# LayerNorm transposes on TensorE in place of DMA transposes, and final statistics taken in the last chunk

### What is the reference?

```python
# x: (8, 2048, 1024) float32, one row of 2048 tokens per core
def attn(x, w_lhs, w_rhs):
    scores = einsum('nsd,ntd->nst', x * w_lhs, x * w_rhs)
    return einsum('nst,ntd->nsd', softmax(scores, axis=2), x)

def ffn(x):                       # 8 experts, top 2, hidden 1024; shared hidden 4096
    xf = x.reshape(-1, 1024)
    shared = silu(xf @ shared_w1.T) * (xf @ shared_w2.T) @ shared_w3.T
    scores = sigmoid(xf @ router_w.T)
    gates = scores * top2_mask(scores + expert_bias)
    h1, h2 = split(einsum('td,ehd->teh', xf, w12), 2, axis=-1)
    routed = einsum('teh,edh->td', silu(h1) * h2 * gates[:, :, None], w3)
    return shared + routed        # every expert is computed for every token

x = x + layernorm(attn(layernorm(x), w_lhs, w_rhs))
x = x + layernorm(ffn(layernorm(x)))
```

### What does the change do?

Both sets of DMA transposes, issued by ScalarE, become transposes on TensorE into two small PSUM tiles, each evicted by a copy on VectorE. The first product of the scores waits for afm, and only the product with negb waits for negb. The sums and the sums of squares of the final LayerNorm are taken for each accumulator right behind its last accumulation, in the last chunk of a pass, and no longer together behind the pass.

```diff
--- before.py
+++ after.py
@@ -193,7 +193,7 @@
              "s_trd s_v s_sc s_x2w s_s1 s_ev s_ev2 s_s2 "
              "s_acc s_gb s_gbe s_ot s_dbg s_cg s_gh "
              "s_x0 s_x1 s_xr0 s_xr1 s_sp0 s_sp1 s_x2r0 s_x2r1 "
-             "s_out0 s_out1 s_gr0 s_gr1 s_ntB s_nt0 s_nt1 s_nt2").split()
+             "s_out0 s_out1 s_gr0 s_gr1").split()
     S = {n: mksem(n) for n in names}
     s_w = [S["s_wA"], S["s_wB"]]
     s_f = [S["s_fA"], S["s_fB"]]
@@ -203,7 +203,6 @@
     s_x2rP = [S["s_x2r0"], S["s_x2r1"]]
     s_outP = [S["s_out0"], S["s_out1"]]
     s_grP = [S["s_gr0"], S["s_gr1"]]
-    s_ntP = [S["s_nt0"], S["s_nt1"], S["s_nt2"]]
     cnt = {n: 0 for n in names}
     _sem_name = {id(S[n]): n for n in names}
 
@@ -343,15 +342,24 @@
             n1_tm[i][:], x_r[i % 2][:], stats["m_ln1"][:, i:i + 1],
             stats["r_ln1"][:, i:i + 1], ALU.subtract, ALU.mult).then_inc(S["s_v"], 1))
         apply_v.append(av)
-        W("scalar", S["s_v"], av)
+        W("tensor", S["s_v"], av)
+        if i == 0:
+            W("tensor", S["s_c"], c_all)
+            W("tensor", S["s_cg"], cg_all)
         for c in range(NCD):
-            inc(S["s_ntB"], 16)
-            E("scalar", lambda e, i=i, c=c: e.dma_start_transpose(
-                out=n1_fm[c][:, i * P:(i + 1) * P],
-                in_=n1_tm[i][:, c * P:(c + 1) * P]).then_inc(S["s_ntB"], 16))
-        tr_after_tile.append(cur(S["s_ntB"]))
-
-    W("vector", S["s_ntB"], cur(S["s_ntB"]))
+            k = i * NCD + c
+            if k >= 2:
+                W("tensor", S["s_trd"], k - 1)
+            tv = inc(S["s_tr"])
+            E("tensor", lambda e, i=i, c=c, k=k: e.transpose(
+                ntrB[k % 2][:], n1_tm[i][:, c * P:(c + 1) * P], idnb[:]).then_inc(S["s_tr"], 1))
+            W("vector", S["s_tr"], tv)
+            dv = inc(S["s_trd"])
+            E("vector", lambda e, i=i, c=c, k=k: e.tensor_copy(
+                n1_fm[c][:, i * P:(i + 1) * P], ntrB[k % 2][:]).then_inc(S["s_trd"], 1))
+        tr_after_tile.append(cur(S["s_trd"]))
+
+    E("vector", lambda e: e.drain())
     afm_last = None
     for c in range(NCD):
         afm_last = inc(S["s_v"])
@@ -416,15 +424,22 @@
 
     def emit_ntr_one():
         gi, n2v = ntr_pending.pop(0)
-        W("scalar", S["s_v"], n2v)
-        r = gi % 3
+        W("tensor", S["s_v"], n2v)
         for c in range(NCD):
-            inc(s_ntP[r], 16)
-            E("scalar", lambda e, gi=gi, c=c: e.dma_start_transpose(
-                out=n2_fm[c][:, gi * P:(gi + 1) * P],
-                in_=n2tm[gi % 3][:, c * P:(c + 1) * P]).then_inc(s_ntP[gi % 3], 16))
-        ntr_tr_done[gi] = (r, cur(s_ntP[r]))
-        gi_tr.append(None)
+            kc = ntr_kc[0]
+            ntr_kc[0] += 1
+            if kc >= 2:
+                W("tensor", S["s_trd"], cur(S["s_trd"]) - 1)
+            tv = inc(S["s_tr"])
+            E("tensor", lambda e, gi=gi, c=c, kc=kc: e.transpose(
+                ntrC[kc % 2][:], n2tm[gi % 3][:, c * P:(c + 1) * P],
+                idnb[:]).then_inc(S["s_tr"], 1))
+            W("vector", S["s_tr"], tv)
+            dv = inc(S["s_trd"])
+            E("vector", lambda e, gi=gi, c=c, kc=kc: e.tensor_copy(
+                n2_fm[c][:, gi * P:(gi + 1) * P], ntrC[kc % 2][:]).then_inc(S["s_trd"], 1))
+        ntr_tr_done[gi] = cur(S["s_tr"])
+        gi_tr.append(cur(S["s_trd"]))
 
     def emit_ST(b):
         q0 = b * QB
@@ -432,7 +447,7 @@
         for it in range(NT):
             k = b * NT + it
             if b == 0 and it == 0:
-                W("tensor", S["s_v"], negb_v)
+                W("tensor", S["s_v"], afm_last)
             if k >= 2:
                 W("tensor", S["s_exp"], k - 1)
             for c in range(NCD):
@@ -440,6 +455,8 @@
                     stp[k % 2][:], a_fm[c][:, it * P:(it + 1) * P],
                     n1_fm[c][:, q0:q0 + QB], start=(c == 0), stop=False,
                     skip_group_check=True))
+            if b == 0 and it == 0:
+                W("tensor", S["s_v"], negb_v)
             stv = inc(S["s_st"])
             E("tensor", lambda e, q0=q0, k=k, v=stv: e.matmul(
                 stp[k % 2][:], onesb[0:1, :], negb_row[:, q0:q0 + QB],
@@ -506,8 +523,7 @@
             W("scalar", S["s_x2w"], x2v)
             ln_stats(x2t[gi % 2][:], gi, "ln2")
             if gi >= 3:
-                r, vv3 = ntr_tr_done[gi - 3]
-                W("vector", s_ntP[r], vv3)
+                W("vector", S["s_tr"], ntr_tr_done[gi - 3])
             n2v = inc(S["s_v"])
             E("vector", lambda e, gi=gi, v=n2v: e.tensor_scalar(
                 n2tm[gi % 3][:], x2t[gi % 2][:], stats["m_ln2"][:, gi:gi + 1],
@@ -530,17 +546,12 @@
 
     while ntr_pending:
         emit_ntr_one()
-    n2_all_tot = (cur(S["s_nt0"]), cur(S["s_nt1"]), cur(S["s_nt2"]))
-
-    def wait_n2_all(eng):
-        for r in range(3):
-            W(eng, s_ntP[r], n2_all_tot[r])
     n2_all_v = cur(S["s_trd"])
     sp_all = (cur(S["s_sp0"]), cur(S["s_sp1"]))
     all_exp_done = exp_done_at_block[-1]
 
     if debug:
-        wait_n2_all("gpsimd")
+        W("gpsimd", S["s_trd"], n2_all_v)
         for c in range(NCD):
             dma("gpsimd", dbg["dbg_n2fm"].rearrange("(c p) t -> c p t", p=P)[c, :, :],
                 n2_fm[c][:], S["s_dbg"])
@@ -553,7 +564,7 @@
     load_table(TBL_SIG)
     for qb in range(NS5):
         if qb == 0:
-            wait_n2_all("tensor")
+            W("tensor", S["s_trd"], n2_all_v)
         for c in range(NCD):
             last = c == NCD - 1
             stv = inc(S["s_st"]) if last else None
@@ -762,6 +773,9 @@
                     else:
                         E("vector", lambda e, tt=tt, ai=ai, v=av: e.tensor_add(
                             acc[ai][:], acc[ai][:], outp[tt][:]).then_inc(S["s_acc"], 1), drain=True)
+                    if ci_ % NCHUNK_P == NCHUNK_P - 1:
+                        acc_tile_ready[(ci_ // NCHUNK_P, ai)] = av
+                        emit_stats_pre(ci_ // NCHUNK_P, ai)
 
         for ck in range(NCHUNK_P):
             ci = pss * NCHUNK_P + ck
@@ -868,6 +882,22 @@
             W("tensor", S["s_ev2"], pev2)
             emit_s2_fix(p)
 
+    acc_tile_ready = {}
+    stats_pre_done = set()
+
+    def emit_stats_pre(pss, ii):
+        si = pss * NACC + ii
+        stats_pre_done.add((pss, ii))
+        rdy_v = acc_tile_ready[(pss, ii)]
+        W("vector", S["s_acc"], rdy_v)
+        W("scalar", S["s_acc"], rdy_v)
+        E("vector", lambda e, ii=ii, si=si: e.reduce_sum(
+            stats["s_lnf"][:, si:si + 1], acc[ii][:], axis=AX), drain=True)
+        sv = inc(S["s_sc"])
+        E("scalar", lambda e, ii=ii, si=si, v=sv: e.activation(
+            sqscr[:], acc[ii][:], ACT.Square,
+            accum_out=stats["ss_lnf"][:, si:si + 1]).then_inc(S["s_sc"], 1))
+
     def emit_phase_e_stats(pss):
         load_table(TBL_LNEXP)
         if pss == 0:
@@ -878,17 +908,10 @@
             for i in range(NACC):
                 dma("gpsimd", dbg["dbg_acc"].rearrange("(n p) d -> n p d", p=P)[i, :, :],
                     acc[i][:], S["s_dbg"])
-        W("vector", S["s_acc"], acc_done_pass[pss])
-        W("scalar", S["s_acc"], acc_done_pass[pss])
         c0 = pss * NACC
         for ii in range(NACC):
-            si = c0 + ii
-            E("vector", lambda e, ii=ii, si=si: e.reduce_sum(
-                stats["s_lnf"][:, si:si + 1], acc[ii][:], axis=AX), drain=True)
-            sv = inc(S["s_sc"])
-            E("scalar", lambda e, ii=ii, si=si, v=sv: e.activation(
-                sqscr[:], acc[ii][:], ACT.Square,
-                accum_out=stats["ss_lnf"][:, si:si + 1]).then_inc(S["s_sc"], 1))
+            if (pss, ii) not in stats_pre_done:
+                emit_stats_pre(pss, ii)
         W("vector", S["s_sc"], cur(S["s_sc"]))
         sl = slice(c0, c0 + NACC)
         E("vector", lambda e, sl=sl: e.tensor_scalar(
```

### What did one profiled run look like?

The page is one execution under the profiler, slowest core; times in us unless marked ns, Lnnn a source line. Parts: engine busy times, 40 slices in busy tenths (PEclk is TensorE's granted clock), DMA queues, the critical chain, the costliest instruction groups (busy, mean ns, idle before and its releaser), DMA issues.

```text
span 3200.8 us, 47323 instructions; the slowest of 8 cores (3153.5 to 3200.8 us)
## 1 busy us (share of the span) xinstructions
PE 2385.7 (75%) x16647; PEld 1639.5 (51%) x16930; DVE 1059.3 (33%) x2007; ACT 440.6 (14%) x1048; POOL 242.8 (8%) x462
## 2 busy tenths in 40 slices
PE   0003965741789999899898995899998998998992
PEld 0000322210466766666666664567666666666661
DVE  3002123132322223444444334322234334334344
ACT  2000221211111111111111112111111111111111
POOL 0000000101011011111101111011110011111000
PEclk9999977876999999999999998999999999999996
DMA  6310011536023344443224444344422344432303
GB/s 165 86 21 7 7 53 46 93 84 126 2 42 55 64 80 80 80 80 62 41 58 80 80 80 89 90 86 80 80 57 38 66 80 80 80 59 40 62 1 105
DMA packets 121689, 213.17 MB, mean 67 GB/s; under 512 B 51497, under 2 KB 51818, under 8 KB 121450
## 3 DMA queue, kind: packets, MB, share of 16 engines
q0 software_dynamic: 65952, 151.11, 25.5%
q1 hardware_dynamic: 14546, 50.61, 5.0%
q10 hardware_dynamic: 40960, 8.42, 1.4%
HBM read 335.91 MB, written 16.84 MB: 110 GB/s over the span
## 4 chain that ended last, share of the span: by engine, by line
PE 61%; DVE 15%; ACTq 13%; issue 4%; DMA 3%; ACT 3%; DVEq 1%; SPq 0%; POOL 0%; POOLq 0%
PE h1p L814 19%; PE h1p L824 18%; PE outp L744 18%; DVE acc L763 7%; ACTq L423 5%; ACTq L349 4%; PE stp L439 4%; ACTq L987 3%; DMA x2r<-x2s 2%; PE gatesp L799 1%; ACT s1t L836 1%; DMA xr<-x 1%; DVE Gt L848 1%; DVE t2t L844 1%; DVE Gt L853 1%
## 5 line engine op out<-in xcount | busy, mean ns | idle before, releaser
L836 ACT ACTIVATE s1t<-h1p 128x256 f32<-128x256 f32 x768 | 295.8, 385 | 2004.6 <-PE h1p L824 2004.2
L844 DVE TENSOR_TENSOR t2t<-h1p,gb 128x256 f32<-128x256 f32 x512 | 217.2, 424 | 842.6 <-ACT s1t L836 769.0
L814 PE MATMUL h1p<-n2fm,sAw 128*128 128x256 bf16 x3072 | 405.2, 276 | 44.6 <-DVE Gt L853 44.5
L744 PE MATMUL outp<-sBw,Gt 128*128 128x512 bf16 x1408 | 367.6, 380 | 94.1 <-DVE acc L763 85.3
L744 PE MATMUL outp<-sAw,Gt 128*128 128x512 bf16 x1408 | 370.5, 382 | 87.5 <-DVE acc L763 76.0
L824 PE MATMUL h1p<-n2fm,sAw 128*128 128x256 bf16 x3072 | 404.6, 275 | 0.0
L814 PE MATMUL h1p<-n2fm,sBw 128*128 128x256 bf16 x3072 | 400.2, 273 | 0.0
L824 PE MATMUL h1p<-n2fm,sBw 128*128 128x256 bf16 x3072 | 398.3, 273 | 0.0
L814 PEld LDWEIGHTS h1p<-n2fm,sAw 128*128 128x128 bf16 x3072 | 299.0, 99 | 166.2 <-issue 61.2
L814 PEld LDWEIGHTS h1p<-n2fm,sBw 128*128 128x128 bf16 x3072 | 298.8, 98 | 121.1 <-issue 11.7
L824 PEld LDWEIGHTS h1p<-n2fm,sAw 128*128 128x128 bf16 x3072 | 303.8, 99 | 38.0
(11 more groups left out here) (97 smaller groups left out, 995.8 us busy)
## 6 DMA issues: line engine op xcount, KB each, us to landing
sAw<-w12t POOLq DMA_DIRECT2D x64, 512.0 KB, 12.8
sBw<-w12t POOLq DMA_DIRECT2D x64, 512.0 KB, 11.8
xr<-x SPq DMA_DIRECT2D x48, 512.0 KB, 4.5
sAw<-w3t POOLq DMA_DIRECT2D x64, 256.0 KB, 22.7
sBw<-w3t POOLq DMA_DIRECT2D x64, 256.0 KB, 22.4
x2s<-x2t SPq DMA_DIRECT2D x16, 512.0 KB, 5.7
sAw<-w1t POOLq DMA_DIRECT2D x32, 256.0 KB, 11.2
sAw<-w2t POOLq DMA_DIRECT2D x32, 256.0 KB, 12.2
```

Of the source, the lines that this page charges most:

```text
L744: inst = e.matmul(outp[tt][:, half * 512:(half + 1) * 512], Gt[jj_ % 3][:, tt * P:(tt + 1) * P], w3t_[j_][:, half * 512:(half + 1) * 512], ...
L814: E("tensor", lambda e, c=c, j=j, jj=jj, tok0=tok0, w12_t=w12_t: e.matmul(h1p[jj % 2][:, 0:TBLK], w12_t[c][:, j * P:(j + 1) * P], n2_fm[c] ...
L836: E("scalar", lambda e, jj=jj, v=evv: e.activation(s1t[jj % 2][:], h1p[jj % 2][:, 0:TBLK], ACT.Silu).then_inc(S["s_ev"], 1))
L844: E("vector", lambda e, jj=jj, tb=tb: e.tensor_mul(t2t[jj % 2][:], h1p[jj % 2][:, TBLK:2 * TBLK], gate_b[tb % 2][:]), drain=True)
```

### What were the times without the change?

| | |
|---|---|
| time, two runs | 3200.41 and 3544.59 us (median 3372.5) |
| time of the profiled execution | 3202.62 us |
| its span, slowest core (core 0) | 3200.8 us |
| spans of all cores | 3153.5 to 3200.8 us |
| granted TensorE clock, mean, core 0 | 0.945 |
| TensorE matmuls (PE) busy | 2385.7 us (75%) |
| VectorE (DVE) busy | 1059.3 us (33%) |
| ScalarE (ACT) busy | 440.6 us (14%) |
| GpSimd (POOL) busy | 242.8 us (8%) |

### Did it help?

New time over old: 0.9203, so faster.

The changed kernel takes 2943.7 us (median of 11 runs) for about 3200 us before: a ratio of 0.9203 with a 95% interval of 0.9185 to 0.9222. In some runs of either kernel a die runs at a lower clock and takes longer; the ratios leave those out, so 2943.7 us is not held against the median of 3372.5 us. The profiled execution's span is 2939.5 us, and all cores lie between 2929.2 and 2939.5 us, where before they lay between 3153.5 and 3200.8 us.

The account below looks back on a forecast made before the run. Up to the first expert matmul, ScalarE's queue of 256 DMA transposes with drains was taken as the bound, not TensorE. Sum: 3203 - 135 (first stretch) - 130 (attention) + 3 (early statistics) = 2941 us; predicted 2940 us, range 2870 to 3030.

Parts of the forecast that it names:

- The first stretch gains 193 - 58 = 135 us.: Up to the first expert matmul: 193 us of DMA transposes leave the path, 58 us of TensorE transposes and VectorE evictions come in.
- A round of transpose and eviction: Both stretches: one TensorE transpose, its VectorE eviction (0.29 us) and the handoff take 0.45 us, so 58 us in either stretch.
- the reload of x: First stretch: at 4.41 us it about covers the 0.81 us apply and 3.6 us of rounds a tile.
- VectorE's own chain of 10.6 us plus 3.6 us of evictions: Attention tile: 9.2 us from Square to end of n2tm, 1.4 us ahead of it, plus 3.6 us of evictions.
- 202 - 58 - 14 = 130 us: Attention stretch gain: 202 us of DMA transposes off, less 58 us of new rounds and 14 us given back for TensorE.
- the 14 us for TensorE at its lower clock: Attention stretch: 14 us given back because TensorE may run its products at the lower granted clock and come last.
- The forecast's own tile: Attention stretch: a tile paced by VectorE's chain, 9.2 us and 1.4 us, plus 3.6 us of evictions.
- The early sums and squares of the final LayerNorm: Last chunks of both passes and tail: about 7 us off the tail, about 10 us of stalls added, net +3 us.
- The way to slower: Both stretches: rounds of 1.7 us cost 41 us more, with 25 us of stalls the kernel ends at 3269 us; slower 0.02.

### Why was the prediction right?

The forecast was 2940 us, range 2870 to 3030; the kernel takes 2943.7 us, from about 3200 us. Main cause of the measured outcome: 256 DMA transposes of 128x128 blocks went through ScalarE's queue one after another at 1.58 us each (1.11 us issue, 0.41 us drain and two gaps of 0.03 us, on the cores that ended last), 202 us in the first stretch (61.4 to 263.4 us), where little else ran, and 202 us in the attention stretch ahead of the Square on which VectorE's LayerNorm waits. With the transposes on TensorE a block costs 0.35 to 0.37 us. With TensorE transposes of the first LayerNorm alone the kernel took 3054 us, with those of the second alone 3081 us, and the two savings add up to that of both.

- "The first stretch gains 193 - 58 = 135 us." It gained 140.5 us (afm, the first work behind the stretch, starts at 125.3 us for 265.8 us on core 0). The DMA transposes held 202 us and not 193 us. A round of transpose and eviction was put at 0.45 us and took 0.37 us: an eviction of 128x128 takes 0.22 us, estimated at 0.29 us, and the transpose itself 0.26 us. One step failed: the reload of x, at 4.41 us a tile, was to pace the stretch and to cover the rounds. It did not; VectorE and TensorE paced it in turn, at 3.92 us a tile, 0.96 us of it for writing n1tm. The Trainium skill, VectorE: DVE Perf Modes, section "The three transpose paths", gives 390 ns on TensorE and 1309 ns by DMA for a 128x128 bf16 block. The Trainium skill, VectorE: DVE Perf Modes, section "Rules for kernel authors", says to take TensorE where a PSUM destination will do. By that rule, the trace agrees on the choice: DMA transposes issued with no drain between them came every 1.29 us; on TensorE the block took 0.26 us. The Trainium skill, TensorE: Matmul & The Clock Gate, section "Part 4: PE-mode transpose", gives about 390 ns for a transpose in isolation and about 275 ns inside a kernel. The trace's 0.26 us is near the latter.
- In the attention stretch the Square was to be free of the eight issues ahead of it, and the tile paced by VectorE's own chain of 10.6 us plus 3.6 us of evictions. This is what happened in the main: with the transposes off both engines (issued by SyncE) an undisturbed tile took 10.8 us, with TensorE transposes 13.4 us, before 21.4 us. The evictions cost 2.8 us with their waits, not 3.6 us. VectorE is not alone in it: TensorE's output products end at nearly the same time and come last in about half of the tiles (20% of the chain of that stretch), without making them longer.
- "202 - 58 - 14 = 130 us" for that stretch, the 14 us for TensorE at its lower clock. It gained 117.5 us (118.8 us with this part alone). Two terms were mis-sized, and they pull against each other, so that the total is closer than its terms; that is luck. The 128 rounds take 16 x 2.8 = 45 us, not 58 us. What is given back is then 202 - 45 - 117.5 = 40 us and not 14 us, and its reason is not TensorE at a lower clock: while ScalarE issued, VectorE did the reciprocal and y1p of the next tile, its first step of LayerNorm work, beside it. Without issues they stand on the path: a bare tile takes 10.8 us, while the old tile had 21.4 - 8 x 1.58 = 8.7 us beside its issues; that is 2.1 us a tile, and 29 us in the 14 tiles that have issues ahead of their Square (the last 16 issues stand behind the last tile). The forecast's own tile (10.6 + 3.6 us for 21.4 us) held this loss, but its sum took all of the 202 us off. Another 9 us were hidden in the first tiles of the second and the third block of queries, where the issues ran beside TensorE's output products as well (from 483.97 us, with y1p only at 490.84 us): these two took 16.0 and 17.6 us before, for 21.1 us of their neighbours. That makes 38 of the 40 us by estimates from core 0, and the rest is within the scatter: other runs with the same attention code took 372.0 and 381.6 us for this stretch, where this one took 375.5 us. A higher granted clock (0.75 before, 0.82 to 0.87 in the last eight tiles) goes with about 6 us less TensorE time in eight tiles whose window shrank by 39 us with the issues moved to SyncE, so it is at most a small part of the gain.
- The early sums and squares of the final LayerNorm were to cost 3 us net: 7 us off the tail, 10 us of stalls in the last chunks. With them taken out of the changed kernel again, the local account is about 3 us on cores 0 to 2 and 1.7 us on core 3, but by other terms: on core 0 the last chunks cost 9.0 us in either pass, 18 us and not 10 us, and 7.7 and 7.3 us come off between the last accumulation and the mean of the first and of the second pass, where the forecast had counted one tail alone. That the net came out is luck. In the time of the kernel it is not shown: the ratios with and without them (0.9203 and 0.9181) overlap.
- The way to slower was a round of transpose and eviction of 1.7 us. It took 0.37 us, so that way was closed.

One thing the forecast did not say: part of the gain is the slowest cores coming level. Before, even cores drained 0.41 us behind each transpose and odd ones 0.27 us, and ended 40 us later; the changed kernel's slowest core gained 261 us, but core 1 only 228 us (3157.8 to 2929.4 us).

### What carries over to other kernels?

Look not only at what an engine computes but at what its queue issues: ScalarE was 14% busy and yet, as ACTq, held the path for 395 us. Where an instruction waits with "issue" as its reason, ask what stands ahead of it on its own queue. And when such a block is taken away, count what other engines did beside it, since that comes onto the path: a stretch gets shorter by less than the block.

Moving the issues to an idle queue (SyncE) gave three quarters of the gain of the attention stretch with a change of two words, until that queue too had more to issue in a tile than a tile lasts: eight transposes and a store took 10.75 us and the tile 10.8 us, with the loads of x still to come.

### What did the runs show of the hardware?

- A DMA transpose of a 128x128 bf16 block holds ScalarE's queue for 1.11 us on core 0 when 0.41 us of drain stand behind it, and for 1.26 us when no drain does: 32 KB in 1.29 us, or 25 GB/s, from one queue.
- The drain behind it takes 0.41 us on the even cores and 0.27 us on the odd ones, in the same program.
- SyncE issued the same transposes at 1.25 us each (10.02 us for eight) while the weights were loading, but eight of them took 13.15 us once, at 667 us.
- VectorE evicts a 128x128 bf16 block from PSUM in 0.18 us a piece where two stand back to back (0.36 us for two), 0.22 us by the median of single records.
